# Attention block on one core: the order of masks, scores and the transposed maxima on TensorE

## The chip, the cores and the metric

The kernel runs on one core of one Trainium2 chip. The metric is the time of one execution on the device in microseconds (us), the median over several runs. Profiles are of one execution each, and every time inside a profile is counted from the first instruction of its span.

## The reference

The input x is 32 sequences of 128 tokens with 144 channels; a condition vector of 144 channels belongs to each sequence. The reference is one transformer block with modulation:

```
mod = silu(c) @ Wa + ba                       # six rows of 144: shift, scale, gate, twice
x = x + g_msa * attn(modulate(ln(x), sh_msa, sc_msa))
x = x + g_mlp * mlp(modulate(ln(x), sh_mlp, sc_mlp))
attn: q, k, v = y @ Wq, y @ Wk, y @ Wv        # 16 heads of 9 channels
      scores = q k^T / 3, causal mask, softmax, times v, then @ Wp + bp
mlp:  silu(y @ W1 + b1) @ W2 + b2             # hidden width 576
```

## The kernel before, in words

The program has two phases. In the first, attention is computed for one sequence after another; in the second, the hidden layer is computed for pairs of sequences. The change touches the first phase alone.

**Scores are computed twice.** For each sequence the 16 heads are handled in two halves of eight, called h = 0 and h = 1. The kernel needs the maximum of each row of scores, so it first computes the scores with the query on the partitions (`scores_by_query`, line 1148), on top of a causal mask that a matmul writes to the two PSUM banks 3 and 4 (`mask_scores`, line 1136). VectorE reduces them to maxima (`maxima`, line 826), GpSimd splits these into two bf16 parts (`maxima_parts`, lines 433 and 435), TensorE transposes the parts (`transpose_m`, line 1167), ScalarE copies the result to SBUF (`evacuate_mT`, line 600), and SyncE issues two DMAs that place the rows beside the transposed queries (`place_maxima`, line 273). Only then can the scores be computed with the key on the partitions (`scores_by_key`, line 1179, banks 5 and 6): the maxima are subtracted inside this matmul. ScalarE takes the exponential (`exponentials`, line 609; each half of the heads in two pieces of 128x512), GpSimd zeroes what the mask excludes (`select`, line 422), and TensorE multiplies by the values (`weigh`, line 1199).

**The matmuls of masks and scores use 64, 54 or 56 rows of the array**, in pairs: one works on partitions 0 to 63, the other on 64 to 127. `weigh` uses groups of 32 columns. The other matmuls around them use all 128 rows and 128 columns: transposes (lines 1077, 1078, 1120, 1167, 1208, 1214, 1215), the projection to queries, keys and values (`front_qkv`, lines 1099 to 1105), and the output projection (lines 1220, 1221).

**The order of work is written out by hand.** Each engine has its own function `step`, called once per sequence; a loop holds four steps in each round. In the step of sequence i, TensorE computes the scores by query of sequence i, the scores by key of sequence i-1 (called `one`), the weighted sums and the projection of sequence i-2 (`two`), and prepares sequences i+1, i+2 and i+4. An engine takes its instructions in the order of the program and waits at semaphores. Three of these waits matter here:

- `front_qkv` for sequence i+2 writes PSUM bank 1. The transposed maxima of half 1 lie in the last columns of the same bank. So it waits until ScalarE has copied them out: `pe.wait_ge(s["mT_ev"], 2 * b - 4)`, which for sequence i+2 means the copy `evacuate_mT` of sequence i-1, half 1, of the same step.
- `exponentials` of sequence i-1, half 0, waits for the scores by key of that half (`st_done`).
- `context_by_token` (line 1208) waits for ScalarE's copy of the weighted sums (`evacuate_ctx`, line 618), which stands on ScalarE behind the two exponentials of half 0 and the three copies of the projection (`evacuate_qkv`, lines 588 and 592).

Later in the step, `project` (line 1220) waits for ScalarE's copy `evacuate_back` (line 626), and the scores by query of the next step wait for VectorE's copy of the transposed keys (`evacuate_T`, line 835).

Of the kernel before, what the change touches and what calls it, by code (L numbers as in the profile page):

```python
# [59 lines left out]
def build(nc, x, cond, Wq, Wk, Wv, Wp, bp, W1, b1, W2, b2, Wa, ba, out):  # L60
    gates_dram = nc.dram_tensor("gates", [NB, 2 * D], F32, kind="Internal").ap()
    ctx = ExitStack()
    with ctx:
# [125 lines left out]
        def due(count):  # L189

            return not (isinstance(count, int) and count <= 0)

        def later(i, u, d):

            return i + (u + d) // 4, (u + d) % 4
# [329 lines left out]
        def _(act):  # L525
# [42 lines left out]
            def scale_y(i, u):  # L568
                b, p = 4 * i + u, u % 2
                scaled_high(b, p, 0, bank[B_XT], 0, "xT_done", ("qkv_done", b - 1), "zhi_ready")  # L570
# [24 lines left out]
            def evacuate_mT(i, u, h):  # L595
                b, p = 4 * i + u, u % 2
                act.wait_ge(s["mT_done"], 2 * b + h + 1)
                if due(32 * b):
                    act.wait_ge(s[f"m_placed{h}"], 32 * b)
                a.copy(mT[h][:, :], m_slot[h][0:2 * HH, :]).then_inc(s["mT_ev"], 1)  # L600

            def exponentials(i, u, h, e):

                b, p, n = 4 * i + u, u % 2, ORDER[e]
                act.wait_ge(s["st_done"], 4 * b + 2 * h + e + 1)
                if e == 0:
                    if due(2 * b + h - 3):
                        act.wait_ge(s["pv_done"], 2 * b + h - 3)
                a.activation(P[p][h][:, n * HH // 2:(n + 1) * HH // 2, :],  # L609
                             bank[ST_BANK[n]][:, :].rearrange("p (h t) -> p h t", t=128), ACT.Exp,  # L610
                             scale=SCALE).then_inc(s["exp_done"], 1)
# [30 lines left out]
            def step(i, u, behind, more):  # L642
                if more >= 3:
                    scale_y(*later(i, u, 3))
                if behind >= 1 and more >= -1:
                    evacuate_mT(*later(i, u, -1), 1)
                    exponentials(*later(i, u, -1), 0, 0)
                    exponentials(*later(i, u, -1), 0, 1)
                if more >= 2:
                    evacuate_qkv(*later(i, u, 2))  # L650
                if more == 1:
                    act.wait_ge(s["mod2_mm"], 1)
                    evacuate_shift(1, bank[B_QKV])
                    evacuate_scale(1, bank[B_QKV], 256)
                if behind == 0:
                    act.wait_ge(s["gates_mm"], 1)
                    a.copy(gates[:, :, :], bank[B_CTX][0:NB, 0:2 * D].rearrange("p (n d) -> p n d", n=2)).then_inc(s["gates_ev"], 1)
                if behind >= 2:
                    evacuate_ctx(*later(i, u, -2))
                if more == -2:  # L660
                    hidden(0, 0, (0,))
                if more >= 0:
                    evacuate_mT(i, u, 0)
                if more >= 5:
                    normalize1(*later(i, u, 5))
                if behind >= 1 and more >= -1:
                    exponentials(*later(i, u, -1), 1, 0)
                if behind >= 2:
                    evacuate_back(*later(i, u, -2))
                if behind >= 1 and more >= -1:  # L670
                    exponentials(*later(i, u, -1), 1, 1)
                if behind == 0:
                    deviation(3, GROUPS[2], NB)
                    a.activation(table[:, :], cond_silu[:, D:D + 1], ACT.Exp)
                if more == -1:
                    scale_y2(0, 0)
                    a.activation(table[:, :], cond_silu[:, D:D + 1], ACT.Silu)
                if more == -2:
                    hidden(0, 0, range(1, FC))
# [345 lines left out]
        def _(pe):  # L1025
# [101 lines left out]
            def mask_scores(i, u, h):  # L1127

                b, p = 4 * i + u, u % 2
                for half in range(2):  # L1130
                    for n, k in enumerate(S_BANK):
                        last_max = 4 * b + 2 * h + n - 1
                        if half == 0 and due(last_max):
                            pe.wait_ge(s["max_done"], last_max)
                        rows = slice(64 * n, 64 * n + 64)
                        mmul(bank[k][:, :].rearrange("p (h t) -> p h t", t=128)[:, :, 64 * half:64 * half + 64],  # L1136
                             mask[rows, half, :], ident2[rows, :].unsqueeze(1).to_broadcast([64, HH // 2, 64]),
                             start=(half == 0), stop=False, skip_group_check=True)
# [14 lines left out]
            def transpose_m(i, u, h):  # L1153

                b, p = 4 * i + u, u % 2
                pe.wait_ge(s["mm_ready"], 2 * b + h + 1)
                if h == 0:

                    pe.wait_ge(s["yT_ready"], min(b + 4, NB) if isinstance(b, int) else b + 4)
                else:  # L1160

                    pe.wait_ge(s["resid_ready"], min(b + 3, NB) if isinstance(b, int) else b + 3)
                    if isinstance(b, int) and b == NB - 2:
                        pe.wait_ge(s["scale_ev1"], 1)
                    if isinstance(b, int) and b == NB - 1:
                        pe.wait_ge(s["shift_placed1"], 1)
                tr(m_slot[h], mm[h][:, :], identb[:, :]).then_inc(s["mT_done"], 1)  # L1167

            def scores_by_key(i, u, h):

                b, p = 4 * i + u, u % 2
                pe.wait_ge(s[f"m_placed{h}"], 32 * b + 32)
                last_exp = 4 * b + 2 * h
                if due(last_exp):
                    pe.wait_ge(s["exp_done"], last_exp)
                for c in range(HH // 2):
                    for n in ORDER:
                        head = h * HH + 2 * c + n
                        last = mmul(bank[ST_BANK[n]][:, c * 128:(c + 1) * 128], operand(u, 1, head, M_ROW + 2),  # L1179
                                    operand(u, 0, head, M_ROW + 2), start=True, stop=True)  # L1180
                        if c == HH // 2 - 1:
                            last.then_inc(s["st_done"], 1)
# [57 lines left out]
            def step(i, u, behind, more):  # L1240
                one, two = later(i, u, -1), later(i, u, -2)
                if more >= 0:
                    mask_scores(i, u, 0)
                if behind >= 1 and more >= -1:
                    transpose_m(*one, 1)
                if more >= 0:
                    scores_by_query(i, u, 0)
                if behind >= 1 and more >= -1:
                    scores_by_key(*one, 0)
                if more >= 2:  # L1250
                    front_qkv(*later(i, u, 2))
                if more == 1:
                    second_modulation()
                if behind >= 2:
                    weigh(*two, 0)
                    weigh(*two, 1)
                if more in (0, -1):
                    shift_weights(-more)
                if more >= 1:
                    front_T(*later(i, u, 1), 0)  # L1260
                if more >= 0:
                    mask_scores(i, u, 1)
                if more == -1:
                    front_x2(0, (0,))
                if more == -2:
                    expand(0, 0, (0,))
                if behind == 0:
                    gate_modulation()
                if behind >= 2:
                    context_by_token(*two)  # L1270
                if more >= 0:
                    transpose_m(i, u, 0)
                    scores_by_query(i, u, 1)
                if behind >= 1 and more >= -1:
                    scores_by_key(*one, 1)
                if more >= 4:
                    front_x(*later(i, u, 4))
                if more == -2:
                    expand(0, 0, (1,))
                if behind >= 2:  # L1280
                    context_back(*two)
                if more >= 1:
                    front_T(*later(i, u, 1), 1)
                if more == -1:
                    front_x2(0, (1,))
                if more == -2:
                    expand(0, 0, (2,))
                if behind >= 2:
                    project(*two)
# [103 lines left out]
```

## Time and profile before

| what | value |
|---|---|
| time, median of 3 runs | 363.91 us (363.47 to 364.35) |
| the profiled execution's own time | 362.06 us |
| its span, first to last instruction | 360.3 us |
| TensorE busy | 328.9 us, 91% of the span |
| VectorE busy | 246.4 us, 68% |
| ScalarE busy | 236.1 us, 66% |
| GpSimd busy | 210.5 us, 58% |
| mean granted TensorE clock | 0.972 |

The profiled execution is 1.85 us faster than the median of the runs; 1.76 us of its time lie outside the span. The first phase with its regular steps lies between about 27 and 260 us of the span, the second phase behind it. A timeline lists instructions by their start; matmuls in a row from one line are merged into one row with their count. Starts of matmuls are recorded, their ends are modelled, so the time that a matmul takes from the engine is read as the distance to the next start.

### The profile page before, as it was taken

What the parts mean: (1) busy time and instruction counts of PE and PEld (TensorE: products, weight loads), DVE (VectorE), ACT (ScalarE), POOL (GpSimd) and SP (SyncE); (2) the same over time, 40 slices, a digit from 0 to 9 for tenths busy, and PEclk for the clock granted to TensorE, in tenths of its full rate; (3) what the DMA queues carried; (4) which work ended last, traced back from release to release, by engine and by line L of the source; (5) the groups of instructions that cost most, each with busy time, mean ns of one, the idle gap of its engine ahead of it and who ended that gap; (6) DMA issues with size and microseconds to landing.
All of it is one profiled execution on the core that took longest, in us unless ns stands there. A gap on an engine that the chain in (4) does not pass through costs nothing.

```text
span 360.3 us, 13129 instructions
## 1 busy us (share of the span) xinstructions
PE 328.9 (91%) x4086; PEld 253.4 (70%) x4086; DVE 246.4 (68%) x665; ACT 236.1 (66%) x611; POOL 210.5 (58%) x524
## 2 busy tenths in 40 slices
PE   5748599999999999999999999988689799999996
PEld 3234367676777677777777776765459699999996
DVE  5459598788788788788788888867446435434531
ACT  4133577787777877877878877744357466776672
POOL 6333377787787778778778778775314523223222
PEclk9999599999999999999999999999869999999999
DMA  3910000001000000000000000100001232332232
GB/s 86 318 41 7 0 12 19 12 16 15 12 9 14 13 9 13 15 9 11 16 9 13 18 13 15 17 11 11 15 5 25 60 55 45 64 65 41 58 66 49
DMA packets 21681, 11.75 MB, mean 33 GB/s; under 512 B 3488, under 2 KB 21331, under 8 KB 21652
## 3 DMA queue, kind: packets, MB, share of 16 engines
q1 hardware_dynamic: 21652, 11.39, 14.8%
q8 instruction: 15, 0.25, 0.3%
q14 instruction: 14, 0.11, 0.1%
HBM read 8.73 MB, written 2.40 MB: 31 GB/s over the span
## 4 chain that ended last, share of the span: by engine, by line
PE 76%; DVE 9%; ACT 5%; POOL 4%; issue 3%; SPq 1%; DMA 1%; ACTq 0%; POOLq 0%; DVEq 0%
PE bank L1352 10%; PE bank L1199 9%; PE bank L1120 7%; PE bank L1148 5%; PE bank L1136 5%; PE bank L1220 4%; PE bank L1179 4%; PE bank L1099 3%; PE bank L1208 3%; PE bank L1337 3%; PE bank L1340 2%; PE bank L1339 2%; PE bank L1338 2%; PE bank L1077 2%; PE bank L1221 2%
## 5 line engine op out<-in xcount | busy, mean ns | idle before, releaser
L422 POOL TENSOR_SCALAR_AFFINE_SELECT P<-P 128x512 f32<-128x512 f32 x128 | 81.2, 635 | 33.0 <-ACT P L609 32.9
L826 DVE TENSOR_REDUCE mx<-bank 128x4 f32<-128x512 f32 x128 | 82.1, 683 | 6.0 <-PE bank L1148 4.5
L609 ACT ACTIVATE P<-bank 128x512 f32<-128x512 f32 x128 | 72.6, 594 | 16.0 <-PE bank L1179 15.9
L699 ACT ACTIVATE hT<-bank,b1c 128x256 f32<-128x256 f32 (+1 forms) x80 | 36.6, 473 | 30.0 <-PE bank L1340 29.9
L835 DVE COPY qkT<-bank 128x1024 bf16<-128x1024 bf16 x64 | 43.6, 681 | 4.0 <-PE bank L1120 4.0
L1120 PE MATMUL bank<-identb,stack 128*128 128x128 bf16 x512 | 40.9, 225 | 1.9 <-POOL stack L413 1.1
L1352 PE MATMUL bank<-w,hT 128*128 128x144 f32 (+1 forms) x320 | 42.0, 286 | 0.0
L600 ACT COPY mT<-bank 16x128 bf16<-16x128 bf16 x64 | 16.2, 254 | 38.8 <-PE bank L1167 38.8
L386 POOL COPY tn<-tn 128x32 f32<-128x32 f32 x64 | 13.4, 212 | 47.8 <-DVE tn L789 47.0
L1352 PEld LDWEIGHTS bank<-w,hT 128*128 128x128 f32 (+1 forms) x320 | 40.2, 190 | 0.0
L1120 PEld LDWEIGHTS bank<-identb,stack 128*128 128x128 bf16 x512 | 32.6, 100 | 9.8 <-issue 8.3
L1199 PE MATMUL bank<-P,vx 128*20 128x128 f32 (+1 forms) x1024 | 35.5, 281 | 1.8 <-DVE gated L865 1.8
L815 DVE TENSOR_TENSOR resid<-bank,stack 128x288 f32<-128x288 f32 x32 | 14.7, 458 | 28.0 <-ACT vx L592 27.9
L588 ACT CAST stack<-bank 128x432 bf16<-128x432 f32 x64 | 30.3, 532 | 5.3 <-PE bank L1105 5.3
L1199 PEld LDWEIGHTS bank<-P,vx 128*20 128x20 f32 (+1 forms) x1024 | 25.8, 98 | 11.0 <-issue 7.9
L506 POOL TENSOR_TENSOR xr<-xr,gated 128x144 f32 (+1 forms) x32 | 15.7, 495 | 28.2 <-DVE gated L1000 27.5
L789 DVE TENSOR_SCALAR tn<-xr,rstd,nmr 128x144 f32 (+1 forms) x37 | 13.3, 393 | 27.0 <-PE bank L1078 26.9
L798 DVE SCALAR_TENSOR_TENSOR zl<-bank,scaleT,zh 128x128 fp32r<-128x128 f32 x64 | 22.1, 345 | 12.5 <-ACT zrest L565 12.2
L565 ACT ACTIVATE zrest<-bank,chosen,scaleT 128x128 fp32r<-128x128 f32 x64 | 29.7, 464 | 0.0
L564 ACT ACTIVATE zh<-bank,scaleT 128x128 fp32r<-128x128 f32 x64 | 23.6, 369 | 6.8 <-PE bank L1078 6.8
L1136 PE MATMUL bank<-ident,mask 64*128 64x256 bf16 x256 | 25.8, 278 | 1.1 <-DVE mx L826 1.1
L1337 PE MATMUL bank<-zh,w_hi 128*128 128x256 f32 x80 | 24.3, 303 | 2.7 <-DVE zrest L800 2.7
(161 smaller groups left out, 763.2 us busy)
## 6 DMA issues: line engine op xcount, KB each, us to landing
bcg<-gates SPq DMA_DIRECT2D x64, 72.0 KB, 2.9
out<-xr SPq DMA_DIRECT2D x15, 144.0 KB, 2.7
qkT<-mT SPq DMA_DIRECT2D x128, 2.0 KB
xr<-in_x SPq DMA_DIRECT2D x1, 1152.0 KB, 7.3
xr<-in_x SPq DMA_DIRECT2D x1, 576.0 KB, 5.0
w<-in_L_cond_W SPq DMA_DIRECT2D x2, 288.0 KB
xr<-in_x SPq DMA_DIRECT2D x1, 432.0 KB, 3.6
wa_a<-in_L_cond_Wa SPq DMA_DIRECT2D x1, 288.0 KB
```

The source lines that it names most:

```text
L422: g.affine_select(out=part, in_=part, compare_op=ALU.is_ge, fill=0.0, base=0, pattern=[[0, HH // 2], [1, 128]], channel_multiplier=-1).the ...
L565: a.activation(zrest[p][:, cols], src[:, 128:256], ACT.Identity, bias=chosen[:, one], scale=scaleT[n][:, 1, one]).then_inc(s[ready], 1)
L588: last = a.copy(high_slots(p, w), src.unsqueeze(2).to_broadcast([128, H, 3, HD]))
L609: a.activation(P[p][h][:, n * HH // 2:(n + 1) * HH // 2, :], bank[ST_BANK[n]][:, :].rearrange("p (h t) -> p h t", t=128), ACT.Exp, scale=S ...
L699: a.activation(hT[q][0:n, c, :], bank[H_BANK[c]][0:n, 0:256], ACT.Silu, bias=b1c[0:n, c:c + 1]).then_inc(s["silu_done"], 1)
L826: v.tensor_reduce(mx[:, h, n * HH // 2:(n + 1) * HH // 2], bank[k][:, :].rearrange("p (h t) -> p h t", t=128), AX.X, ALU.max)\
L835: v.tensor_copy(qkT[u][:, w, :, :], bank[B_QKT][:, :].bitcast(BF16) .rearrange("p (j t) -> p j t", t=128)).then_inc(s[("qTev", "kTev")[w]], 1)
L1120: last = tr(dst[:, j * 128:(j + 1) * 128], src, identb[:, :])
L1136: mmul(bank[k][:, :].rearrange("p (h t) -> p h t", t=128)[:, :, 64 * half:64 * half + 64], mask[rows, half, :], ident2[rows, :].unsqueeze( ...
L1199: last = mmul(bank[B_CTX][32 * c:32 * c + rows, h * 128:(h + 1) * 128], vx[u][:, head, 0:rows], P[p][h][:, n * HH // 2 + c, :], start=(e = ...
L1337: mmul(dst, w1_hi[:, f], zh[q][:, :], start=True, stop=False)
L1352: last = mmul(bank[5 + t][:, 0:D], hT[q][0:n, c, t * 128:(t + 1) * 128], w2[0:n, c, :], start=(c == 0), stop=(c == FC - 1))
```

## The change

Three edits. On TensorE, in the first part of a step, the transpose of the maxima of the previous sequence's half 1 moves from between the masks and the scores by query to behind the scores by key. In the second part of a step, the masks of half 1 move from behind the first transposes of line 1120 to just ahead of the scores by query of half 1. On ScalarE, the first exponential of half 0 and the copy of the transposed maxima of half 1 change places. No instruction is added or removed, and no wait's condition changes.

```diff
 # ScalarE, step
                 if behind >= 1 and more >= -1:
+                    exponentials(*later(i, u, -1), 0, 0)
                     evacuate_mT(*later(i, u, -1), 1)
-                    exponentials(*later(i, u, -1), 0, 0)
                     exponentials(*later(i, u, -1), 0, 1)
 # TensorE, step
                 if more >= 0:
                     mask_scores(i, u, 0)
-                if behind >= 1 and more >= -1:
-                    transpose_m(*one, 1)
-                if more >= 0:
                     scores_by_query(i, u, 0)
                 if behind >= 1 and more >= -1:
                     scores_by_key(*one, 0)
+                    transpose_m(*one, 1)
                 if more >= 2:
                     front_qkv(*later(i, u, 2))
...
                 if more >= 1:
                     front_T(*later(i, u, 1), 0)
-                if more >= 0:
-                    mask_scores(i, u, 1)
...
                 if behind >= 2:
                     context_by_token(*two)
                 if more >= 0:
                     transpose_m(i, u, 0)
+                    mask_scores(i, u, 1)
                     scores_by_query(i, u, 1)
                 if behind >= 1 and more >= -1:
                     scores_by_key(*one, 1)
```

## Rows read from the trace of the kernel before

**Rows 1.** Page, busy time: us, share of the span, instructions of each engine.
```profile
PE 328.9 (91%) x4086; PEld 253.4 (70%) x4086; DVE 246.4 (68%) x665; ACT 236.1 (66%) x611; POOL 210.5 (58%) x524
```

**Rows 2.** Windows, sequences 3 to 29: us, busy us (instructions) by engine, clock, DMA.
```profile
53.86:238.17 184.31, 182.26 (x2805) 130.32 (x2804) 152.76 (x355) 143.28 (x373) 143.99 (x348) 1.00 0.07 13
```

**Rows 3.** Timeline, PE, one step: start, us, line, out<-in, count.
```profile
122.26 0.39 PE L1136 MATMUL bank<-ident,mask 64*128 64x256 bf16 x4
122.60 0.23 PE L1167 MATMUL bank<-identb,mm 128*128 128x128 bf16 x1
122.76 0.40 PE L1148 MATMUL bank<-qkT 54*128 54x128 bf16 x8
122.99 0.39 PE L1179 MATMUL bank<-qkT 56*128 56x128 bf16 x8
123.31 0.47 PE L1099 MATMUL bank<-wqkv_hi,zh 128*128 128x432 f32 x1
...
125.85 0.39 PE L1136 MATMUL bank<-ident,mask 64*128 64x256 bf16 x4
126.17 0.44 PE L1208 MATMUL bank<-identf,ctxT 128*128 128x128 f32 x2
126.45 0.22 PE L1167 MATMUL bank<-identb,mm 128*128 128x128 bf16 x1
126.60 0.40 PE L1148 MATMUL bank<-qkT 54*128 54x128 bf16 x8
...
127.15 0.33 PE L1077 MATMUL bank<-identf,tn 128*128 128x128 f32 x1
...
127.65 0.61 PE L1120 MATMUL bank<-identb,stack 128*128 128x128 bf16 x8
...
129.02 0.39 PE L1136 MATMUL bank<-ident,mask 64*128 64x256 bf16 x4
```

**Rows 4.** Timeline, ACT, the same step.
```profile
122.86 0.25 ACT L600 COPY mT<-bank 16x128 bf16<-16x128 bf16 x1 [0.25 <-PE bank L1167]
123.50 1.09 ACT L609 ACTIVATE P<-bank 128x512 f32<-128x512 f32 x2 [0.38 <-PE bank L1179]
124.47 0.95 ACT L588 CAST stack<-bank 128x432 bf16<-128x432 f32 x2
125.43 0.29 ACT L592 COPY vx<-bank 128x144 f32<-128x144 f32 x1
125.61 0.38 ACT L618 COPY ctxT<-bank 128x256 f32<-128x256 f32 x1
126.78 0.25 ACT L600 COPY mT<-bank 16x128 bf16<-16x128 bf16 x1 [0.80 <-PE bank L1167]
```

**Rows 5.** Waits, 60 to 230 us: engine, line, released by, us, times, longest.
```profile
PEld bank L1099 <- ACT mT L600: 0.7, 4, 0.2
```

**Rows 6.** Timelines, PE and ACT: a step whose copy of the maxima was late.
```profile
116.07 0.39 PE L1179 MATMUL bank<-qkT 56*128 56x128 bf16 x8
116.46 0.46 PE L1099 MATMUL bank<-wqkv_hi,zh 128*128 128x432 f32 x1
...
116.02 0.26 ACT L600 COPY mT<-bank 16x128 bf16<-16x128 bf16 x1 [0.30 <-PE bank L1167]
```

**Rows 7.** Timelines, PE and ACT: the end of another step.
```profile
134.55 0.61 PE L1120 MATMUL bank<-identb,stack 128*128 128x128 bf16 x8
135.18 0.51 PE L1220 MATMUL bank<-wp_a,backT 128*128 128x144 f32 x2
...
135.87 0.39 PE L1136 MATMUL bank<-ident,mask 64*128 64x256 bf16 x4
...
134.75 0.37 ACT L626 COPY backT<-bank 128x256 f32<-128x256 f32 x1
```

**Rows 8.** Timeline, DVE, the step of rows 3.
```profile
125.75 0.46 DVE L815 TENSOR_TENSOR resid<-bank,stack 128x288 f32<-128x288 f32 x1 [0.77 <-ACT vx L592]
...
128.43 0.68 DVE L835 COPY qkT<-bank 128x1024 bf16<-128x1024 bf16 x1
```

## The prediction

> **What bounds the kernel now.** I read the page first: TensorE is busy for 91% of the span, and the other engines for 58 to 68% [rows 1]. Then the table by windows for the stretch from sequence 3's first mask to sequence 30's: 27 steps in 184.31 us, so 6.83 us a step, with TensorE busy for 182.26 of them, at the full granted clock [rows 2]. The reader is to see there that a step of the first phase is a chain of matmuls with hardly a gap. The timeline of TensorE then gives the price of each piece as the distance between two starts [rows 3], that of ScalarE shows what it does beside them [rows 4]. In that step ScalarE works from 123.50 to 125.99 without a break: two exponentials, two casts of the projection, the values, the weighted sums.
>
> The waits complete the picture. TensorE's weight load for the projection (line 1099) waited four times for ScalarE's copy of the transposed maxima [rows 5]. So the wait on bank 1 is live already: in the step of rows 3 the copy starts at 122.86, takes 0.25, and the projection starts at 123.31, just behind it.
>
> **What the change takes away.** Scores by query follow each other at 512 columns for 0.23 us (122.76 to 122.99), and the masks have as many columns (4 matmuls of 256 in pairs, against 8 of 128 in pairs). Yet the masks take 0.34 before a transpose follows, and the lone transpose takes 0.16 before the scores follow [rows 3]. So each passage between matmuls on half the rows and on all rows costs about 0.1 us. There are eight of them in a step, and four remain.
>
> The Trainium skill (TensorEngine Tiling (Array Packing), Key Properties) says that a change of tiling mode, not of the tile alone, drains TensorE; the 0.34 against 0.23 agrees. Taken alone, that rule makes this change faster, which is a rival below.
>
> TensorE's own work thus shrinks by about 0.4 us a step: masks to scores 0.23 in place of 0.34 + 0.16 in the first part (0.27 less), and in the second part the masks no longer drain twice on their own (0.32 + 0.15 become 0.15 + 0.23, and the transposes of line 1208 follow those of line 1120 without a drain, some 0.1 less).
>
> **What the change adds.** The projection of sequence i+2 may not start until ScalarE has copied the transposed maxima out of bank 1. Now that copy stands behind an exponential, and that exponential needs the scores by key, which stand ahead of the transpose. So the path is scores by key, exponential, copy, projection, and none of its links can be early. Before, the copy was made while TensorE computed the scores.
>
> Time of one step, from its first mask, each link by a distance between two starts:
>
> - masks to scores by query: 0.23, as scores to scores [rows 3]. The pair is not in the trace without a drain: 0.22 (no start-up) to 0.34 (as now). I take 0.23, the row with the same columns. Scores by query: 0.23. Sum 0.46.
> - scores by key to first exponential: 122.99 to 123.50, 0.51 [rows 3, 4]. Sum 0.97.
> - exponential to the next ScalarE instruction: two take 0.97 (123.50 to 124.47), so 0.485 [rows 4]. The transpose is done by then: 0.46 + 0.32 + 0.26 (122.60 to 122.86) = 1.04. Its move costs nothing under this cover of 0.4. Copy starts at 1.455.
> - start of the copy to start of the projection: 0.44, from the step where the projection visibly waited (116.02 to 116.46) [rows 6]. The shortest hand-over that I see from ScalarE to TensorE is 0.06 behind the end (134.75 + 0.37 to 135.18) [rows 7], which would make it 0.31; the step of rows 3 has 0.45. I take the row of the same pair. Projection at 1.895, against 1.05 before.
> - projection to values' copy: 123.31 to 125.43, 2.12 [rows 3, 4]; values to weighted sums' copy 0.18. Sum 4.195.
> - that copy to the transposes of line 1208: 0.43, as the other 128x256 copy to its reader (134.75 to 135.18) [rows 7]; at most 0.56 (125.61 to 126.17) [rows 3, 4]. Sum 4.625. TensorE itself could be there earlier: projection to masks took 2.54 (123.31 to 125.85), so it arrives at about 4.35 and waits 0.28. The masks of half 1, which stood here, covered this.
> - line 1208 to transpose 0.28, transpose to masks 0.15 (as to scores, 126.45 to 126.60), masks 0.23, scores by query 0.23, scores by key 0.32 (as 122.99 to 123.31), lines 1077 to 1215 0.50 (127.15 to 127.65) [rows 3]. Sum 6.335.
> - line 1120 to line 1220 0.63, line 1220 to the next mask 0.69 [rows 7]. Sum 7.655.
>
> So 7.66 us a step in place of 6.83. What is queued behind the two waits is the whole rest of the step on TensorE, and on ScalarE the casts, since they need the projection: it idles from about 2.2 to 2.9.
>
> Other waits. The copy starts 0.85 later, so SyncE's DMAs of half 1 leave later; the scores by key that need them stood 3.97 behind the copy's start (122.86 to 126.83, that is 126.60 + 0.23) and now stand 5.515 - 1.455 = 4.06 behind, so they cost nothing. Half 0: the transpose at 126.45 to the next scores by key (129.02 + 0.73) was 3.30, and is 7.66 + 0.46 - 4.905 = 3.215; 0.08 of an unmeasured slack goes. GpSimd's queue gets its first exponential at about the same place of the step as before. VectorE: the copy of the keys ends 3.68 behind the values' start (125.43 to 129.11) [rows 4, 8], so at 7.70, and the next scores by query want it at 7.89: 0.2 to spare. It is the wait that is late next, and I put 0 to 0.1 on it.
>
> **Sum.** 27 steps by 0.83 (7.66 - 6.83) are 22.4 us. Three steps at the ends (sequences 1, 2 and 30) have the same copy behind the same exponential, with other waits in part over it; each can lose between nothing and 0.83, so I estimate 1 us for all. 362.06 + 23.4 = 385.5 against the profiled execution; that one was 1.85 below the median, so 387 against the runs.
>
> With the low ends (0.31 for the hand-over, 0.22 for the masks) a step is 7.50, with the high ends (masks 0.11 more twice, line 1208 0.13 more, VectorE 0.1) 8.1. These give 383 to 399; the upper ones are unlikely together, so the likeliest case's own range is 383 to 393.
>
> **Rivals.**
>
> *The drains are the path (faster).* TensorE is nearly full, and four drains of 0.1 go. If the copy were in time, a step would lose 0.4: 27 by 0.4 is 11, so 353. It needs the projection's wait to be over at about 0.85 of the step. Against it: by the order on ScalarE the copy cannot start before 0.97 even if the exponential took nothing. From 0.4 us of delay at the projection on, this gain is gone. Chance 3%.
>
> *Only the second stall counts.* If the projection did not wait (the exponential started much sooner), ScalarE's chain alone decides: exponential at 0.97, then exponential, copy, exponential, casts (0.485 + 0.25 + 0.485), 0.96 to the values, 0.18, 0.43: line 1208 at 3.76, and 3.03 from there, 6.79 a step. That is 363, no difference. For it: ScalarE is without a break there. Against it: the same as above. Chance 4%.
>
> *Partly hidden (slower, less).* Steps of rows 3 lose up to 0.1 to waits that the longer step swallows, and if the next step's scores by key came out earlier, half of the stall might go: 7.25 a step, 375. Chance 8%.
>
> *The clock falls.* TensorE now idles for about 0.9 and 0.28 us in each step. If the granted clock went to 1.2 GHz, matmuls of some 5 us a step would double: far over 400. In the stretch of rows 2 the clock is full throughout, and no row there idles like this. Chance 3%.
>
> **How the numbers follow.** The forecast, 387, holds 82%. The range reaches down towards the partly hidden case and up to the high ends: 380 to 394. What a measurement of this kernel can tell from no change is about 0.2%, 0.7 us. Slower is the forecast, the partly hidden case and the clock, 93%; faster 4% (the first rival and a little of the second), no difference 3%.
>
> **What would show it.** In the changed profile: the masks and scores by query 0.23 apart; TensorE's wait for the copy of the maxima (line 1099 on line 600 before) at the top of its waits, 0.7 to 0.9 us in each step; ScalarE idle ahead of the casts, released by line 1105; a second, smaller wait of line 1208 on the copy of the weighted sums. The 0.63 from line 1120 to line 1220 stays. The prediction is wrong if the projection starts within 1.2 us of the first mask, or if the steps are under 7.2 us.

## The result and the profile after

The changed kernel takes 382.61 us (median of 4 runs, 380.88 to 384.22) against 363.69 us (median of 4 runs, one more than above): a ratio of 1.0524, 95% interval 1.0469 to 1.0578. It is slower by some 19 us. Its profiled execution took 380.88 us, with a span of 379.2.

The windows of the changed kernel from sequence 3's first mask to sequence 30's, in the columns of [rows 2]:

```profile
55.39:258.07 202.68, 178.79 (x2806) 135.08 (x2806) 151.38 (x355) 145.67 (x373) 144.81 (x348) 1.00 0.07 12
```

27 steps in 202.68 us are 7.51 a step, against 6.83. This stretch has grown by 18.4 of the span's 18.9 us, so the loss is there, step by step. TensorE is busy for 3.5 us less than in [rows 2] (178.79 against 182.26): it works less and waits more. The granted clock is full in both (1.00).

One step of it on TensorE, as in [rows 3]:

```profile
130.78 0.39 PE L1136 MATMUL bank<-ident,mask 64*128 64x256 bf16 x4
131.00 0.39 PE L1148 MATMUL bank<-qkT 54*128 54x128 bf16 x8
131.23 0.40 PE L1179 MATMUL bank<-qkT 56*128 56x128 bf16 x8
131.56 0.23 PE L1167 MATMUL bank<-identb,mm 128*128 128x128 bf16 x1
132.52 0.47 PE L1099 MATMUL bank<-wqkv_hi,zh 128*128 128x432 f32 x1 [0.73 <-ACT mT L600]
...
134.51 0.62 PE L1120 MATMUL bank<-identb,stack 128*128 128x128 bf16 x8
135.25 0.44 PE L1208 MATMUL bank<-identf,ctxT 128*128 128x128 f32 x2
135.53 0.22 PE L1167 MATMUL bank<-identb,mm 128*128 128x128 bf16 x1
135.68 0.39 PE L1136 MATMUL bank<-ident,mask 64*128 64x256 bf16 x4
...
137.57 0.51 PE L1220 MATMUL bank<-wp_a,backT 128*128 128x144 f32 x2
...
138.26 0.39 PE L1136 MATMUL bank<-ident,mask 64*128 64x256 bf16 x4
```

And on ScalarE, as in [rows 4]:

```profile
131.74 0.60 ACT L609 ACTIVATE P<-bank 128x512 f32<-128x512 f32 x1 [0.60 <-PE bank L1179]
132.23 0.24 ACT L600 COPY mT<-bank 16x128 bf16<-16x128 bf16 x1
132.38 0.58 ACT L609 ACTIVATE P<-bank 128x512 f32<-128x512 f32 x1
133.61 0.94 ACT L588 CAST stack<-bank 128x432 bf16<-128x432 f32 x2 [0.66 <-PE bank L1105]
134.65 0.29 ACT L592 COPY vx<-bank 128x144 f32<-128x144 f32 x1
134.82 0.38 ACT L618 COPY ctxT<-bank 128x256 f32<-128x256 f32 x1
```

The masks now take 0.22 before the scores follow, where they took 0.34 before a transpose. The run on half the rows is over at 131.56, and then the chain can be read across both engines: exponential at 131.74, copy at 132.23 right behind it, projection at 132.52 behind the copy. The projection stands at 1.74 us of the step; it stood at 1.05. Then ScalarE waits in its turn for the projection (0.66), and TensorE comes to line 1208 too early, since the masks that stood there are gone: 134.51 to 135.25 is 0.74, where line 1120 before was followed by the masks after 0.55, as its row of the step of [rows 3] shows:

```profile
125.30 0.62 PE L1120 MATMUL bank<-identb,stack 128*128 128x128 bf16 x8
```

The waits between 60 and 240 us, longest in total first (us, times, longest):

```profile
DVE resid L815 <- ACT vx L592: 41.9, 24, 1.9
POOL stack L410 <- DVE resid L815: 37.2, 24, 1.8
PE bank L1099 <- ACT mT L600: 17.9, 24, 0.8
PEld bank L1099 <- ACT mT L600: 17.6, 20, 0.9
ACT stack L588 <- PE bank L1105: 16.3, 24, 0.7
...
PEld bank L1208 <- ACT ctxT L618: 6.7, 23, 0.3
...
PEld bank L1220 <- ACT backT L626: 4.5, 24, 0.2
PEld bank L1099 <- issue: 3.4, 4, 0.9
```

The two longest follow from the late projection: VectorE waits for ScalarE's copy of the values, and GpSimd for VectorE. The wait that happened four times in [rows 5] now stands in every step, with about 0.75 us. In the four steps of the last line, which lie outside the kernel's loop, the profile puts the weight load's part of it down to issue.

### The profile page after: what moved, and what is told of

Read it like the earlier page. It is cut to its first block, busy times and chain, and to the rows that moved or that the text cites. A ratio compares the mean times of both kernels' runs of the same rounds, so it can differ in the third digit from the quotient of the medians.

```text
span 379.2 us, 13129 instructions
## 1 busy us (share of the span) xinstructions
PE 324.0 (85%) x4086; PEld 257.9 (68%) x4086; DVE 245.1 (65%) x665; ACT 238.3 (63%) x611; POOL 211.3 (56%) x524
## 4 chain that ended last, share of the span: by engine, by line
PE 70%; DVE 9%; ACT 8%; issue 8%; POOL 2%; SPq 1%; DMA 1%; ACTq 1%; POOLq 0%; DVEq 0%
PE bank L1349 9%; PE bank L1199 8%; PE bank L1136 5%; PE bank L1220 4%; PE bank L1120 4%; PE bank L1099 4%; PE bank L1179 4%; PE bank L1148 3%; PE bank L1208 3%; PE bank L1077 3%; ACT ctxT L618 3%; PE bank L1334 2%; PE bank L1337 2%; PE bank L1336 2%; PE bank L1335 2%
## 5 line engine op out<-in xcount | busy, mean ns | idle before, releaser
L609 ACT ACTIVATE P<-bank 128x512 f32<-128x512 f32 x128 | 76.0, 595 | 27.5 <-PE bank L1179 26.6
L1099 PE MATMUL bank<-wqkv_hi,zh 128*128 128x432 f32 x32 | 15.6, 488 | 31.3 <-ACT mT L600 20.9
L410 POOL TENSOR_SCALAR stack<-resid 128x288 bf16<-128x288 f32 x32 | 14.6, 458 | 44.9 <-DVE resid L815 44.9
L1099 PEld LDWEIGHTS bank<-wqkv_hi,zh 128*128 128x128 f32 x32 | 6.4, 199 | 35.9 <-ACT mT L600 17.6
```

Source lines behind the costliest of these rows:

```text
L609: a.activation(P[p][h][:, n * HH // 2:(n + 1) * HH // 2, :], bank[ST_BANK[n]][:, :].rearrange("p (h t) -> p h t", t=128), ACT.Exp, scale=S ...
L1099: mmul(dst, zh[p][:, 0:128], wqkv_hi[:, :], start=True, stop=False)
```

## Experiments

The theory: the projection waits for ScalarE's copy of the transposed maxima, which waits for an exponential, which waits for the scores by key; the moved masks bring nothing, because line 1208 then waits for ScalarE. The rivals: the order on TensorE costs by itself; the drains are the path; the later DMAs of the maxima, or the longer run of matmuls on half the rows, cost by themselves.

The experiments are compared with the kernel before in the same session (363.30 us median for the first four, 363.58 for the last three). Where the projection and line 1208 start, in us of the step, is read from one step in the middle of each profile; the length of the step is the mean of the 27.

| kernel | projection starts | line 1208 starts | step, us | time, us | ratio, 95% interval |
|---|---|---|---|---|---|
| before | 1.05 | 3.91 | 6.83 | 363.7 | 1 |
| changed | 1.74 | 4.47 | 7.51 | 382.6 | 1.052 (1.047 to 1.058) |
| copy ahead of the exponential | 1.37 | 4.09 | 7.15 | 372.4 | 1.024 (1.017 to 1.032) |
| masks alone | 1.06 | 3.79 | 6.85 | 362.8 | 1.000 (0.996 to 1.003) |
| first run alone | 1.75 | 4.61 | 7.49 | 382.9 | 1.051 (1.044 to 1.058) |
| two exponentials | 2.23 | 4.96 | 7.99 | 403.3 | one execution |
| changed, maxima in bank 2 | 0.81 | 3.52 | 6.61 | 355.3 | 0.976 (0.969 to 0.983) |
| the same, masks back | 0.82 | 3.66 | 6.60 | 355.6 | 0.978 (0.972 to 0.983) |
| before, maxima in bank 2 | 1.05 | 3.91 | 6.81 | 363.3 | 0.999 (0.995 to 1.003) |

**One edit undone: the copy ahead of the exponential again.**

```diff
-                    exponentials(*later(i, u, -1), 0, 0)
                     evacuate_mT(*later(i, u, -1), 1)
+                    exponentials(*later(i, u, -1), 0, 0)
```

> The changed kernel with one edit undone: on ScalarE the copy of the transposed maxima of half 1 stands ahead of the first exponential again. Theory (the projection waits for the copy, which waits for the exponential): the copy starts behind the transpose alone, at about 1.04 us of the step, the projection at 1.33 in place of 1.74; line 1208 at 4.06; a step of 7.09 us in place of 7.51, so about 371 us. Rival (the order on TensorE costs the time, the place on ScalarE does not matter): 382 to 383 us as the changed kernel.

372.39 us, where about 371 was expected. TensorE in it:

```profile
127.02 0.23 PE L1167 MATMUL bank<-identb,mm 128*128 128x128 bf16 x1
127.60 0.46 PE L1099 MATMUL bank<-wqkv_hi,zh 128*128 128x432 f32 x1 [0.34 <-ACT mT L600]
```

And ScalarE:

```profile
127.29 0.26 ACT L600 COPY mT<-bank 16x128 bf16<-16x128 bf16 x1 [0.69 <-PE bank L1167]
127.46 1.09 ACT L609 ACTIVATE P<-bank 128x512 f32<-128x512 f32 x2
```

The wait shrinks from 0.73 to 0.34, and the step with it by 0.35. So undoing the exchange gives back about half of the loss. The other half stays, since the copy cannot start before the transpose is done, which now stands behind the scores. The exchange without the move of the transpose was not run, so the two halves are not shown to hold by themselves. The projection is 0.32 later than in the kernel before, and the step 0.32 longer. The place on ScalarE does matter, against the rival.

**The suspected cost doubled: two exponentials ahead of the copy.**

```diff
                     exponentials(*later(i, u, -1), 0, 0)
-                    evacuate_mT(*later(i, u, -1), 1)
                     exponentials(*later(i, u, -1), 0, 1)
+                    evacuate_mT(*later(i, u, -1), 1)
```

> The changed kernel with both exponentials of half 0 ahead of the copy of the maxima, so the suspected cost is doubled. Theory: the projection starts one exponential later, 0.49 us in each of 28 steps, about 396 us. Rival (the place of the copy on ScalarE does not matter): 382 to 383 us.

The step is 7.99, which is 0.48 above the changed kernel, one exponential. The whole time, 403.25 us in one execution, went 7 us past the expectation. 12.9 us of the 22.3 by which its span is longer than the changed kernel's lie in the 27 steps. From sequence 30 on, this kernel took 128.32 us at a mean granted clock of 0.89, the changed one 121.13 at 0.97 (the first line is of the kernel with two exponentials, the second of the changed one):

```profile
273.18:401.50 128.32, 116.29 (x1006) 106.08 (x1005) 57.57 (x187) 69.06 (x175) 40.42 (x94) 0.89 0.21 40
```

```profile
258.07:379.20 121.13, 108.83 (x1006) 100.12 (x1005) 57.16 (x187) 68.82 (x175) 40.69 (x96) 0.97 0.22 42
```

The other 2.2 us lie ahead of sequence 3. Why the clock was lower behind the steps is not settled by one execution.

**The masks of half 1 alone.**

```diff
                 if more >= 1:
                     front_T(*later(i, u, 1), 0)
-                if more >= 0:
-                    mask_scores(i, u, 1)
...
                     transpose_m(i, u, 0)
+                    mask_scores(i, u, 1)
                     scores_by_query(i, u, 1)
```

> The kernel before with one edit alone: the masks of half 1 stand just ahead of their scores by query; the transpose of half 1's maxima and ScalarE's order stay as before. Theory (without the masks in front of it, line 1208 waits for ScalarE's copy of the weighted sums, and this gives back what the two drains bring): line 1208 at about 3.79 us of the step, a step of 6.82, so no difference, 362.5 to 364.5 us. Rival (TensorE's drains are the path): 0.2 us less in each of 27 steps, 358 us.

362.78 us in 12 runs, ratio 0.9995: no difference.

```profile
125.51 0.62 PE L1120 MATMUL bank<-identb,stack 128*128 128x128 bf16 x8
126.25 0.44 PE L1208 MATMUL bank<-identf,ctxT 128*128 128x128 f32 x2
126.52 0.22 PE L1167 MATMUL bank<-identb,mm 128*128 128x128 bf16 x1
126.67 0.39 PE L1136 MATMUL bank<-ident,mask 64*128 64x256 bf16 x4
126.90 0.39 PE L1148 MATMUL bank<-qkT 54*128 54x128 bf16 x8
```

Line 1208 now follows line 1120 after 0.74, not sooner: it waits for ScalarE's copy. The masks and drains that stood here were cover for that wait. TensorE's busy time in the 27 steps fell (180.44 us, against 182.26 in [rows 2]) without any gain in time.

**The first run alone.** The same lines of the changed kernel moved back, so that the masks of half 1 stand in front of line 1208.

> The changed kernel with the masks of half 1 back in front of line 1208, so that only the first run (and the exchange on ScalarE) is left of the change. Theory: the projection still starts at 1.74 us of the step; the masks cover the wait of line 1208 again, which comes at 4.60; a step of 7.40 in place of 7.51, about 379.5 us. Rival (the moved masks and line 1208's wait are what costs): under 370 us.

382.90 us, step 7.49: a miss by 3 us. Line 1208 comes at 4.61 as expected, and the masks cover its wait. But what follows takes 2.88 (7.49 - 4.61), and not the 2.80 that I had taken. Two of its waits, between 60 and 240 us:

```profile
PEld bank L1220 <- ACT backT L626: 5.2, 24, 0.3
...
PEld bank L1214 <- DVE ctxn L855: 1.8, 10, 0.2
```

In the changed kernel, VectorE's division does not appear among the waits, and the wait of line 1220 sums to 4.5 us. Together this is 2.5 us more in 24 steps, 0.10 a step. But these are waits of weight loads, which overlap the matmuls. Between the starts of the matmuls the same two places grew by 0.06 a step in the mean (line 1077 to 1214 takes 0.315 against 0.278, line 1120 to 1220 0.650 against 0.626). That is most of the gain that was expected and did not come (0.11 expected, 0.02 measured), not all of it. So the moved masks are neutral: in front of line 1208 they cover its wait, and behind it they give VectorE and ScalarE time to finish. The whole loss of the change is that of the first run and the exchange on ScalarE.

**What makes the projection wait, taken away.** The transposed maxima of half 1 are put in bank 2, which is free from the copy of the keys to the next transposes of the queries. The transpose then waits for that copy, line 1120 waits for the copy of the maxima, and the projection no longer does. The second phase's first write to bank 2 waits for the last of these copies.

```diff
-        m_slot = [bank[k][:, 448:512].bitcast(BF16) for k in (B_XT, B_QKV)]
+        m_slot = [bank[k][:, 448:512].bitcast(BF16) for k in (B_XT, B_QKT)]
 # front_qkv
-                if due(2 * b - 4):
-                    pe.wait_ge(s["mT_ev"], 2 * b - 4)
 # front_T, w == 0
+                    if due(2 * b - 2):
+                        pe.wait_ge(s["mT_ev"], 2 * b - 2)
 # transpose_m, h == 1
-                    pe.wait_ge(s["resid_ready"], min(b + 3, NB) if isinstance(b, int) else b + 3)
...
+                    pe.wait_ge(s["kTev"], min(b + 2, NB) if isinstance(b, int) else b + 2)
 # expand, j == 0, c == 0
+                        pe.wait_ge(s["mT_ev"], 2 * NB)
```

> The changed kernel with the transposed maxima of half 1 in PSUM bank 2 (free between the copy of the keys and the next transposes of the queries) in place of bank 1, so the projection no longer waits for their copy; the order of all engines stays as changed. Theory (the wait of the projection on that copy is the whole loss; what is left is ScalarE's chain to the weighted sums' copy, on which line 1208 waits): projection at about 0.85 us of the step, line 1208 at 3.65, a step of 6.70 in place of 7.51, so about 360.5 us. Rival (ScalarE's later copy and the later DMAs of the maxima, or the long run on half the rows, cost by themselves): over 370 us.

355.25 us, ratio 0.976: from 5% slower than before to 2.4% faster, by the place of 64 columns. The order of every engine is that of the change. (Some lines have other numbers in this kernel: 1097 is the projection, 1163 the transpose, 1175 the scores by key, 1204 the old line 1208.) One step of it on TensorE:

```profile
125.48 0.39 PE L1136 MATMUL bank<-ident,mask 64*128 64x256 bf16 x4
125.71 0.39 PE L1148 MATMUL bank<-qkT 54*128 54x128 bf16 x8
125.93 0.39 PE L1175 MATMUL bank<-qkT 56*128 56x128 bf16 x8
126.25 0.23 PE L1163 MATMUL bank<-identb,mm 128*128 128x128 bf16 x1
126.29 0.44 PE L1097 MATMUL bank<-wqkv_hi,zh 128*128 128x432 f32 x1
...
128.26 0.62 PE L1120 MATMUL bank<-identb,stack 128*128 128x128 bf16 x8
129.00 0.44 PE L1204 MATMUL bank<-identf,ctxT 128*128 128x128 f32 x2
...
132.08 0.39 PE L1136 MATMUL bank<-ident,mask 64*128 64x256 bf16 x4
```

The projection follows the transpose by 0.04, at 0.81 of the step. The copy of the maxima and its DMAs come as late as the order on ScalarE makes them, and TensorE does not wait for them in these steps. It is 5 us faster than I expected. Half of this lies in the 27 steps, with 6.61 in place of 6.70: the two casts take 0.82 here before the values' copy follows, where the kernel before took 0.96 [rows 4], and so line 1208 comes at 3.52 and not at 3.65. Two more us lie outside these steps (174.5 us of the span, against the changed kernel's 176.5); why is open. ScalarE in it:

```profile
127.57 0.90 ACT L588 CAST stack<-bank 128x432 bf16<-128x432 f32 x2
128.39 0.29 ACT L592 COPY vx<-bank 128x144 f32<-128x144 f32 x1
```

**The same with the masks of half 1 back in front of line 1208.**

> As the kernel with the maxima in bank 2, and the masks of half 1 back in front of line 1208. Theory: TensorE spends its wait for the weighted sums' copy on the masks; line 1208 at 3.7 us, a step of 6.52 by TensorE, up to 6.6 with VectorE's division in half of the steps, so 355 to 358 us, faster than both kernels. Rival (two drains less bring nothing, another chain holds the step at 6.83): 363 us.

355.64 us: as expected in time, and faster than both kernels, but no faster than the one above. TensorE reaches line 1208 without the long wait, and the waits for VectorE's division and for ScalarE's copy ahead of the output projection take the place of it: they sum to 1.7 and 5.4 us between 60 and 220 us, against none and 4.5. Either order gives 6.60 us a step.

**Control: the kernel before with the maxima in bank 2.**

> Control: the kernel before, with the maxima of half 1 in bank 2 and nothing else changed. Theory: there the copy was in time in most steps, so moving it brings the 0.07 us of every fourth step at most: no difference, 362.5 to 364 us. Rival (the other bank itself saves time): as much as the kernels above gain, 355 to 360 us.

363.31 us, ratio 0.999: no difference. In the old order the copy was in time, so the other bank brings nothing by itself. Together the three runs show that the change loses by the projection's wait on bank 1 and by nothing else of size. They also show what the order brings once this wait is gone: about 0.2 us a step (6.81 to 6.60). The kernel with the masks back has it too, so it comes from the first part of the step, where two of the four drains go; the two of the second part bring nothing.

## Why the prediction was right, and where a step of it was off

The measured 382.6 us lies within the stated range (380 to 394), 4.4 below the 387 forecast, and the mechanism forecast is the one that the runs show.

- *The masks 0.23 from the scores*: 0.22. *Drains of about 0.1*: the masks' 0.34 became 0.22. In [rows 3] the transpose behind the masks may also have waited a little for GpSimd's parts; a passage without such a wait, from the scores by key to the transpose, takes 0.33 in the changed kernel (131.23 to 131.56). The Trainium skill (TensorEngine Tiling (Array Packing), Key Properties) says that a change of tiling mode drains TensorE; the 0.34 against 0.22 agrees. That fewer drains make this change faster, the first rival, does not hold while another wait ends last. With that wait gone, in bank 2, the kernel took 355.25 us, near the rival's 353; but a step gained 0.2 and not 0.4.
- *Exponential at 0.97, copy at 1.455*: 0.96 and 1.45.
- *Copy to projection 0.44*: this step missed. It measured 0.29 (132.23 to 132.52): the copy ends and the projection starts 0.05 later, as at the shortest hand-over, which I had kept as the low end. I had taken the longer value from the one pair that I saw waiting [rows 6]. In that step the projection started 0.39 behind the scores by key, where [rows 3] has 0.32 without a wait, so the copy held it by at most 0.07, and most of the 0.44 was TensorE's own time. With 0.29 my own sum gives 7.51 a step, which is what came, and 383 in place of 387. That it agrees so closely is in part luck: the projection started 0.05 behind the copy in the 20 steps inside the loop, but 0.14 behind it in the other 7.
- *ScalarE idle ahead of the casts*: 16.3 us in 24 steps, 0.68 each, released by line 1105. *The 0.63 ahead of line 1220*: stays.
- *Line 1208 waits 0.28 for the weighted sums' copy*: there is a wait, but its size is not shown. The weight load waits 6.7 us in 23 steps, 0.29 each; it had waited before as well, 0.21 each, while the masks ran (the row below, between 60 and 230 us of the kernel before). The 0.28 itself rests on an arrival at 4.35, and 1.895 + 2.54 is 4.435: a drain of about 0.1 was taken off without being written down.

```profile
PEld bank L1208 <- ACT ctxT L618: 5.3, 25, 0.2
```

- *VectorE's copy of the keys is late next*: it did not appear among the waits.
- *1 us for the steps at the ends*: the span grew by 0.5 outside the 27 steps, 1.5 more ahead of them and 1.0 less behind them.
- *Partly hidden, the clock, no wait at all*: none came. The clock stayed at 1.00 in the stretch although TensorE stood still for 0.73 us in every step.

## What to carry to other kernels

Before an instruction is moved on a full engine, look at who copies its output out, what stands ahead of that copy in the copying engine's queue, and which later instruction wants the same bank. A copy of 0.25 us that was in time by 0.2 us became the pace of the kernel when its transpose moved back and an exponential stepped ahead of it. Where a better order costs a wait, look whether the data can lie somewhere else: the same order was 5% slower or 2.4% faster by the bank in which 16 rows were put.

## What was not expected of the hardware

The hand-over from a ScalarE copy to the matmul that waits for it, counted from the copy's end, was 0.05 us in the changed kernel and with the copy first (127.29 + 0.26 to 127.60), and not the 0.18 of [rows 6]; what else the projection waited for in that step of before is open. This holds for the 20 steps inside the loop. In the 7 of the 27 that are written out ahead of the loop and behind it, the hand-over was 0.14 in both kernels; why is open. And a wait that is covered by other work can make removing drains worthless: moving the masks alone took two of the eight drains of a step away and left the time as it was, 362.78 against 363.30 us.
